# A fused transformer layer on eight cores: one order per engine for the first stage and the attention, with free-floating query projections

### What does this kernel compute?

```python
xn = layernorm(x)                                  # x: 4 x 4096 x 1024
# attention: 16 heads, 64 plain + 32 rotary dims, keys and values from a latent of 256
q   = concat(heads(xn @ Wq, 64), rope(heads(xn @ Wqr, 32)))
lat = xn @ Wkvd
k   = concat(heads(lat @ Wku, 64), broadcast(rope(xn @ Wkr)))
v   = heads(lat @ Wvu, 64)
s   = where(causal, q @ k.T / sqrt(96), -inf)
m   = max(s, axis=-1)
att = exp(s - m) / (sum(exp(s - m)) + exp(lobo_log)) @ v @ Wo
# feed-forward: 4096 wide, inputs rounded to 1/256, piecewise-linear GELU on 33 points
h   = round256(xn @ w1 + b1)
ffn = round256(round256(pwl_gelu(h)) @ w2 + b2)
out = x + att + ffn
```

### Which lines change?

The barrier between the first stage and the attention goes. One model, `program_orders`, lays down a list for each engine from the first load to the last head, in which items of both stages stand mixed; the first stage's products now go through the attention's own three passage banks and two ring slots. The normalisation's scaling moves from VectorE to ScalarE, and the rotary sums from VectorE to GpSimd. Buffers of the first stage are moved to where the attention's first two heads don't write; later buffers wait for `front_over`. In the first stage only pair 0 of the plain queries is projected; the other 28 projections (7 pairs by 4 blocks) wait for one load of 3.5 MB, issued when the first stage is over. They are no longer put in fixed places of the score stream: they stand in a queue of their own (`late`), and the model takes one where its start plus 0.09 us is below that of the next ring item plus 0.06, the next score unit plus 0.08 and the next value product plus 0.1. The feed-forward stage is as before, but the first loads of w1 wait also for the last query projection.

```diff
--- before.py
+++ after.py
...
+def front_items():
+    slabs = [q for s in range(8) for q in (("lat", s, 0), ("lat", s, 1), ("kr", s))]
+    heads = [q for b in range(4) for q in (("q", b), ("rope", b, 0))]
+    pair = [q for i in range(8) for q in (("key", 0, i), ("value", 0, i))]
+    return ([("tr", t) for t in range(32)], slabs, heads, pair, [("rope", b, 1) for b in range(4)],
+            [("query", p, b) for p in range(1, 8) for b in range(4)])
...
-    late = [("query", pair, b) for pair in range(1, 8) for b in LATE]
-    out = late[:12] + [("value", 0, i) for i in range(8)]
-    late = late[12:]
...
-        if late and U % 3 == 2:
-            out.append(late.pop(0))
...
+        if k in PASSAGE:
+            n = len(order["passage"])
+            if n >= 3:
+                need.append(("read", order["passage"][n - 3]))
+        elif k != "pv":
+            n = len(order["ring"])
+            if n >= 2:
+                need.append(("slot", order["ring"][n - 2]))
...
+        elif k == "query":
+            need.append(("load", "late", 0))
...
+        elif k == "st":
+            h, qb, cut, _ = units[q[1]]
+            need += [("std", 31), ("load", "const", 0)]
+            if h == 0:
+                need.append(("read", ("key", 0, max(kt for kt, _, _ in cut) // 4)))
+            if cut[0][0] == 0 and qb % 2 == 0:
+                need.append(("m", h, qb // 2))
...
+        def offer(engine, queue, need, lead, *tag):
+            if queue:
+                ready = known(need)
+                if ready is not None:
+                    start = max(free[engine], ready)
+                    options.append((start + lead, len(options), start, engine, queue, tag))
+        for queue, lead in ((tiles, 0.0), (slabs, 0.02), (heads, 0.04), (rings, 0.06), (pair0, 0.3),
+                            (streams, 0.08), (ropes, -0.5 if not tiles else 0.15),
+                            (pvs, 0.1),
+                            (late, 0.09)):
+            if queue:
+                offer("pe", queue, pe_needs(queue[0]), lead)
+        if std:
+            offer("act", std, [("aggr", std[0][1])], -0.1)
...
+        _, _, start, engine, queue, _ = min(options, key=lambda o: o[:2])
+        q = queue.pop(0)
...
+    SPARE = QC[:, 1:8, :].rearrange("p a b -> p (a b)")
+    SLAB = SPARE[:, 0:6144].rearrange("p (n k c) -> p n k c", n=3, k=8)
+    WQR = SPARE[:, 6144:10240].rearrange("p (k c) -> p k c", k=8)
...
+    def front_over(e):
+        e.wait_ge(s_xn, 32)
+        e.wait_ge(s_pass, max(AT_PASS[q] for q in PASSED if q[0] in ("tr", "lat", "q")) + 1)
+        e.wait_ge(s_slot, max(AT_RING[q] for q in FILLED if q[0] in ("kr", "rope")) + 1)
+        e.wait_ge(s_free, max(AT_FREE[q] for q in EMPTIED if q[0] in ("kr", "rope")))
+        e.wait_ge(s_taken, max(AT_TAKEN[q] for q in TAKEN if q[0] in ("tr", "lat", "q")))
+        e.wait_ge(s_ks, 8)
+        e.wait_ge(s_qs, 8)
...
+        def key_sum(s):
+            e.wait_ge(s_free, AT_FREE["kr", s])
+            e.tensor_tensor(KA[0][64:96, s * 512:(s + 1) * 512], CSK[64:96, 0, :],
+                            CSK[64:96, 1, :], ALU.add).then_inc(s_ks, 1)
...
+        def scale(t):
+            e.wait_ge(s_nb, t + 1)
+            if t >= 5:
+                e.wait_ge(s_pass, AT_PASS["tr", t - 5] + 1)
+            e.activation(xnt[:, t % 5, :], xtile[:, t % 5, :], AF.Identity,
+                         bias=mv[:, t % 5, 4:5], scale=mv[:, t % 5, 3:4]).then_inc(s_xn, 1)
...
+        for q in ORDER["pe"]:
+            if q[0] in PASSAGE:
+                passage_of(q)
+            elif q[0] == "pv":
+                weighted(q[1])
+            else:
+                ring_of(q)
...
-        e.wait_ge(s_pmm, len(PSTEPS))
-        stage_end(e, 1)
...
```

More of the change, by code:

```diff
@@ L45, in host_tables @@
     return tiles, order, tok_q, cq, sq, csk, tri, far
[L48 to L176, removed]
@@ L265, in row_of @@
     return oi - oi % 4 + (0, 2, 1, 3)[oi % 4]
[L268 to L279, removed]
+PASSAGE = ("tr", "lat", "q", "key", "value", "query", "st")
@@ new lines, in program_orders @@
+def program_orders(units, stream, items):
+    begins, ends = bounds_of_maxima(items)
+    tiles, slabs, heads, pair0, ropes, late = (list(q) for q in front_items())
+    final = {h: ("st", max(i for i, u in enumerate(units) if u[0] == h)) for h in range(H)}
+    seen = {}
+    free = dict.fromkeys(("pe", "act", "dve", "pool", "sp", "dma"), 0.0)
+    order = {k: [] for k in ("pe", "act", "dve", "pool", "sp", "passage", "ring", "taken", "emptied")}
+    sp_heads = [("qh", h, b) for b in range(4) for h in range(2)]
+    sp_rows = [("m", h, half) for h in range(H) for half in range(2)]
+    sp_planes = [("plane", 1), ("plane", 2), ("plane", 3)]
+    sp_queries = [("qh", h) for h in range(2, H)]
+    sp_keys = [("kh", p, half) for p in range(1, 8) for half in range(2)]
+    sp_sums = [("y", p) for p in range(7)]
+    pool_first = [("load",) + q + (t,) for q, t in LOADS]
+    pool_after = [("second",), ("load", "late", 0, None)]
+    x_left = [("x", t) for t in range(32)]
+    stats, aggr, std, recip, bias, scale = ([(k, t) for t in range(32)] for k in
+                                            ("stats", "aggr", "std", "recip", "bias", "scale"))
+    reads, slots, copies, adds, invs = [], [], [], [], []
+    ksums, qsums, rows, norms, pvs = [], [], [], [], []
+    rings, streams = list(items), list(stream)
+    FRONT = ([("read", ("tr", t)) for t in range(32)] + [("scale", 31)]
+             + [("pe", ("lat", 7, i)) for i in range(2)] + [("ksum", 7)]
+             + [("qsum", b, g) for b in range(4) for g in range(2)])
@@ L281, in streamed @@
     def streamed(*widths):
         return sum(w / 2350 + 0.0026 for w in widths)
[L284 to L292, removed]
-        if h % 2 == 0 and h >= 2:
-            sp_plan.append(("y", h))
@@ L493, in attention_order, with keys_needed, pe_time @@
-    for _ in range(4):
-        advance_sp()
-        advance_act()
-        advance_dve()
-    return pe, act, dve, pool, t_pe
-def ring_counts(items):
-    seen, out = {}, []
-    for q in items:
-        seen[q[0]] = seen.get(q[0], 0) + 1
-        out.append(seen[q[0]])
-    return out
+    def keys_needed(q):
+        return max((at + w - 1) // 512 for _, at, w, _ in q[2]), max(oi for oi, *_ in q[2]) // 4
+    def pe_time(q):
+        if q[0] == "tr":
+            return 0.48
+        if q[0] in ("lat", "kr"):
+            return 16 * streamed(256)
+        if q[0] in ("q", "query"):
+            return 8 * streamed(512)
+        if q[0] == "rope":
+            return 16 * streamed(512)
+        if q[0] == "key":
+            return 2 * streamed(512)
+        if q[0] == "value":
+            return 8 * streamed(128)
+        if q[0] == "st":
+            return streamed(*(w for _, _, w in units[q[1]][2])) + 0.056 * sum(
+                kt % 2 == 0 and kt // 2 >= 4 * units[q[1]][1] for kt, _, _ in units[q[1]][2])
+        if q[0] == "pv":
+            return sum(w for _, _, w in units[q[1]][2]) / 128 * 0.0305
+        if q[0] == "turn":
+            return 0.15
+        return sum(streamed(w) + 0.056 * (at + w == 256 * (oi + 1)) + 0.003 for oi, at, w, _ in q[2])
@@ new lines, in pe_needs @@
+    def pe_needs(q):
+        k = q[0]
+        need = []
+        if k in PASSAGE:
[6 more added lines that the diff above has]
+                need.append(("slot", order["ring"][n - 2]))
+        if k == "tr":
+            need += [("scale", q[1]), ("load", "idn", 0)]
+        elif k in ("lat", "kr"):
+            need += [("read", ("tr", t)) for t in range(4 * q[1], 4 * q[1] + 4)]
+            need += [("load", "kvd", 0), ("load", "kr", 0)]
+        elif k in ("q", "rope"):
+            need += [("read", ("tr", t)) for t in range(8 * q[1], 8 * q[1] + 8, 2)]
+            need.append(("load", "wq", 0) if k == "q" else ("load", "qr", 0))
+        elif k == "query":
+            need.append(("load", "late", 0))
+        elif k in ("key", "value") and q[1] == 0:
+            need += [("read", ("lat", q[2], 0)), ("read", ("lat", q[2], 1)),
+                     ("load", "ku" if k == "key" else "vu", 0)]
+        elif k in ("key", "value") and q[1] >= 2:
+            h = 2 * q[1] - 3
+            need.append(("pe", final[h] if k == "key" else ("pv", final[h][1])))
+        elif k == "st":
[5 more added lines that the diff above has]
+                need.append(("m", h, qb // 2))
+        elif k == "pv":
+            h, qb, cut, _ = units[q[1]]
+            need.append(("read", ("st", q[1])))
+            if cut[0][0] == 0:
+                if h or qb:
+                    need.append(("copy", 4 * h + qb - 1))
+            need.append(("read", ("value", h // 2, max(kt for kt, _, _ in cut) // 4 if h == 0 else 7)))
+        elif k == "max":
+            h = q[1]
+            if h == 0:
+                part, block = keys_needed(q)
+                need += [("read", ("key", 0, part)), ("ksum", part), ("qh", 0, block),
```

(222 more changed lines are left out.)

1188 lines of the change are left out of this document (544 added, 644 removed).

### What did one profiled run look like?

One profiled execution on the slowest core, in us unless ns is written; L12 is line 12 of the kernel. 1 busy time (PEld: TensorE's weight loads), 2 busy tenths in 40 slices (PEclk: granted clock), 3 DMA queues, 4 the chain that ended last, 5 costly groups with the idle time before them and its releaser, 6 DMA issues.

```text
span 1518.8 us, 36150 instructions; the slowest of 8 cores (1496.5 to 1518.8 us)
## 1 busy us (share of the span) xinstructions
PE 1419.0 (93%) x11296; PEld 793.5 (52%) x11296; DVE 1198.8 (79%) x1395; ACT 1074.0 (71%) x1780; POOL 191.1 (13%) x380
## 2 busy tenths in 40 slices
PE   2778899999999999999999999969999999999997
PEld 1554444456666666656666666634444444444443
DVE  4767757779998999998989999228898888888851
ACT  1442244578898998898988898957777777777710
POOL 2210100010011111111110111002320000000011
PEclk9989887779999999999999999989999999999999
DMA  6892100322434424252120100056776556665565
GB/s 163 188 235 66 32 10 1 67 41 56 82 68 82 96 54 85 41 110 40 26 41 13 44 13 17 2 173 209 228 238 202 186 190 192 194 186 188 189 206 152
DMA packets 86020, 167.30 MB, mean 110 GB/s; under 512 B 28192, under 2 KB 34496, under 8 KB 85248
## 3 DMA queue, kind: packets, MB, share of 16 engines
q1 hardware_dynamic: 65344, 104.03, 23.3%
q0 software_dynamic: 20496, 60.96, 17.8%
HBM read 154.30 MB, written 35.65 MB: 125 GB/s over the span
## 4 chain that ended last, share of the span: by engine, by line
PE 82%; DVE 6%; DMA 5%; issue 4%; ACT 1%; POOL 1%; SPq 0%; DVEq 0%; ACTq 0%; POOLq 0%
PE ps L1085 16%; PE ps L1000 16%; PE ps L1138 13%; PE ps L1111 12%; PE ps L1048 9%; PE ps L959 3%; PE ps L1071 3%; DMA xts<-xt 3%; PE ps L1028 2%; PE ps L1019 2%; PE ps L1123 2%; PE ps L969 1%; DMA wkr_sb<-wkr 1%; PE ps L1005 1%; PE ps L948 1%
## 5 line engine op out<-in xcount | busy, mean ns | idle before, releaser
L1206 ACT ACTIVATE et<-ps 128x512 bf16<-128x512 f32 x1088 | 575.7, 610 | 89.1 <-PE ps L1048 47.5
L1379 DVE TENSOR_REDUCE mx<-ps 128x1 f32<-128x1024 f32 x448 | 524.8, 1218 | 46.9 <-PE ps L1000 37.3
L1085 PE MATMUL ps<-qh,ka 115*128 115x512 bf16 (+3 forms) x1280 | 385.9, 352 | 2.5 <-DMA qh<-kr 0.7
L1000 PE MATMUL ps<-ka,qh 112*128 112x512 bf16 (+1 forms) x1152 | 335.0, 378 | 5.0 <-issue 3.0
L1111 PE MATMUL ps<-xnTq,w1c 128*128 128x512 bf16 x1024 | 244.0, 382 | 10.7 <-DMA w1c<-w1bf 10.7
L1048 PEld LDWEIGHTS ps<-va,et 128*128 128x128 bf16 x4352 | 208.9, 98 | 82.3 <-issue 17.4
L1048 PE MATMUL ps<-va,et 128*128 128x65 bf16 x4352 | 236.0, 194 | 1.0 <-ACT et L1206 1.0
L1085 PEld LDWEIGHTS ps<-qh,ka 115*128 115x128 bf16 x1280 | 121.7, 98 | 123.3 <-issue 58.2
L1111 PEld LDWEIGHTS ps<-xnTq,w1c 128*128 128x128 bf16 x1024 | 100.7, 99 | 133.5 <-issue 14.7
L1252 ACT ACTIVATE t<-ps,b1t 128x512 f32<-128x512 f32 x128 | 86.7, 679 | 109.8 <-PE ps L1111 109.8
L1274 ACT ACTIVATE g<-t,biases 128x1024 f32<-128x1024 f32 x128 | 145.5, 1137 | 0.2
(11 more groups left out here) (111 smaller groups left out, 1464.6 us busy)
## 6 DMA issues: line engine op xcount, KB each, us to landing
w1c<-w1bf SPq DMA_DIRECT2D x128, 256.0 KB, 3.6
w2c<-w2bf SPq DMA_DIRECT2D x128, 256.0 KB, 3.2
xtile<-xb SPq DMA_DIRECT2D x32, 512.0 KB, 7.0
w1bf<-w POOLq DMA_DIRECT2D x8, 1024.0 KB, 8.6
w2bf<-w POOLq DMA_DIRECT2D x8, 1024.0 KB, 8.2
xts<-xt POOLq DMA_DIRECT2D x32, 256.0 KB, 5.1
rsd<-os POOLq DMA_DIRECT2D x32, 256.0 KB, 3.9
rl<-rsd POOLq DMA_DIRECT2D x32, 256.0 KB, 4.5
```

The source lines that it names most:

```text
L1000: ins = e.matmul(bank[:, m:m + wd], QH[0:112, hd % 3, oi * 128:(oi + 1) * 128], KA[0:112, hd % 4, at + m - pos:at + m - pos + wd], start=T ...
L1085: ins = e.matmul(bank[:, at:at + w], KA[0:115, h % 4, kt * 128:(kt + 1) * 128], QH[0:115, h % 3, q0:q0 + w], start=True, stop=not own)
L1206: e.activation(weights(U)[:, 0:w], bank[:, 0:w], AF.Exp, scale=SCALE96).then_inc(s_ex, 1)
L1379: e.reduce_max(MX[:, row_of(oi), at:at + 1], slot(n), axis=AX.X).then_inc(s_mx, 1)
```

### How fast was the old version?

| | us |
|---|---|
| median of 3 runs | 1525.41 (1520.44 to 1715.7) |
| the profiled execution | 1520.33 |
| its span, slowest of 8 cores | 1518.8 (the eight: 1496.5 to 1518.8) |
| TensorE matmuls busy | 1419.0 (93%) |
| VectorE busy | 1198.8 (79%) |
| ScalarE busy | 1074.0 (71%) |
| GpSimd busy | 191.1 (13%) |

### What was predicted before the run?

The prediction took loads to bound the joint first stage and TensorE the attention: 128 + 757 + 30 = 915 us, 85 us earlier. With the feed-forward stage unchanged, it forecast 1440 us, range 1402 to 1478.

### What happened to the run time?

New time over old: 1.0252, so slower.

The changed kernel took 1563.1 us where the kernel before took 1525.4, a ratio of 1.0252 with a 95% interval of 1.0202 to 1.0301 (medians and ratio of undisturbed executions; over all of them the medians are 1626.8 and 1526.1). Run once more on another chip it gave 1561.3 us and a ratio of 1.0314 (1.0289 to 1.0338). So the change made the kernel 2.5 to 3.1% slower, and the forecast was 1440 us.

What follows compares the result with a forecast made beforehand.

Steps and rivals of the forecast that it cites:

- 915 us: End of the attention after the change, 85 us earlier than the 1000 us before.
- 26 MB at 225 GB/s: Joint first stage: bytes still to load before it ends, some 120 us, so its end was put at 128 us.
- The sum: End of the attention after the change: 128 first stage, 757 TensorE work left, 30 allowed for losses, 915 us.
- 46 us went to low clock and starting up: Kernel before, up to the attention's end: the sum gives 954 us, 1000 was measured; 30 allowed after.
- the same sum: Kernel before, end of the attention: 187 + 722 + 38 + 7 gives 954 us, where 1000 was measured.
- a term of 7 us in that sum: Kernel before: last summand of 187 + 722 + 38 + 7, which the prediction doesn't explain.
- TensorE's 45.1 us a head: Settled attention, TensorE the limit: 2412 value products in 400 us, 272 a head; 16 heads make 722 us.
- 757 us of work: TensorE after the first stage: 722 us for 16 heads, less 15.5 for head 0's maxima, plus 51 for 28 query projections.
- the queries might leave head 2 waiting: Early attention: queries give way to scores, so head 2 may wait and VectorE stand still some 20 us.
- the feed-forward stage would be unchanged: After the attention: same time as before, so the 85 us gained there carry through to 1440 us.
- The named way to the other side: Attention: fixed lists fit the chip badly, 6 us a head in 16 heads, about 1535 us; slower by over 2%: 0.02.
- a chance of 0.05: Whole kernel, all outcomes not faster by over 2%: within 2% 0.03, slower by over 2% 0.02.

Runs made afterwards that it cites:

- the cap on the lead: Kernel with all queries in one burst, plus maxima costed 0.105 us instead of 0.06 while over one head ahead, from head 3 on: 1545.7 us, 1.0232.
- the best one: Changed kernel with late queries in one burst, maxima at most one head ahead from head 3 on, and weight conversions moved: 1518.1 us, 1.0032.

### Why was the prediction wrong?

The main cause of the outcome is the pace of the settled attention. The joint lists let VectorE's maxima run ahead of the scores, at some 41 us a head (an estimate: VectorE's busy share of 456 in 500 us before, times 45.1), until they stop, for queries at heads 4 and 10 and for keys at other pairs. Meanwhile TensorE is left with scores and value products alone. That ScalarE's exponentials then set the pace is read from the traces and not tried: in the two holes of 32 and 36 us ScalarE waited only 1.1 and 0.2 us for TensorE ahead of its exponentials, where it had waited 40.4 in 500 us before. After a hole the rows of maxima are late as well (TensorE waited 11.4 us for them between 400 and 900 us). In that stretch TensorE did 4926 matmuls where the kernel before did 5521, which is 33.6 us more lost in the median over the cores, and the attention ended 48 us later. With the queries in one burst, the maxima held to one head ahead, and the weight conversions moved away from behind the rows, the joint kernel lost 3.8 us in that stretch and took 1518.1 us, 1.0032 of the kernel before, where the changed kernel on the same chip took 1561.3.

That names the loss, but not the whole miss. The prediction had the attention end at 915 us. It ended at 1024.8 on the slowest core, 110 us later, and at 978.5 with the pace restored. So some 46 us of the miss are the order of the lists, and some 64 a gain of the first stage that wasn't there even so.

Point by point:

- **That the joint first stage would end at about 128 us, paced by 26 MB at 225 GB/s.** Wrong, and this is one of the two steps that failed. The bytes were about right, but the transfers kept that rate only up to 40 us and ran at 148 GB/s at 80 to 100 us; the last rotary query product started at 158.6 us. TensorE idled 34.0 us ahead of the transposes, 19.1 of them for ScalarE's scaling. By 187 us the kernel was ahead by 10.8 us of TensorE work. It then lost some 16 us between 187 and 220 us (before 5.5 on core 4 and 1.3 on core 7): the maxima stood almost alone, at a granted clock of 0.50 between 190 and 210 us. The load of the late queries' weights was issued at 172.3 us and the transfers were over by 190, but the first such query ran at 205.6 us; why the list has it no earlier was not tried. The sum had no term for this. Which link of the chain (loads, statistics, scaling, the fixed order) sets the pace of the first stage was not tried.
- **That 46 us went to low clock and starting up before, of which 30 would remain.** This took a low clock just after the barrier (0.81 and 0.76 between 200 and 300 us) for a cost of the barrier. Only cores 4 and 5 had it, with TensorE busy all of the 40 us at 0.81; core 7 was granted 1.00 and 0.91 and ended its attention at 967.2 us, 13 us behind the same sum and not 46 (a term of 7 us in that sum has no row either). Why two cores had the lower clock no run shows.
- **That TensorE's 45.1 us a head would hold after the change.** This is the other step that failed, and the one that turned no gain into a loss. It was read from 400 to 800 us of the kernel before, where the maxima stayed about a head ahead and TensorE lost nothing, and it is a property of that order, not of the work. After the change 2640 value products in 500 us, 272 a head, make 51.5 us a head, 12 late queries among them. The sum had 757 us of work and 30 lost for the rest of the attention; 866 passed from 158.6 to 1024.8 us.
- **That the queries might leave head 2 waiting and VectorE still for some 20 us, within the range.** The mechanism was right, the place and the size were not: it came at heads 4 and 10, with 32 us without a maximum the first time. With the queries in one burst the attention ended 18 us earlier, of the 48 that the change had lost. With the queries at fixed places in the score stream it ended some 9 us earlier, at a ratio of 1.0256 where the change itself has 1.0314 on a chip of nearly the same speed. The queries' rule is therefore a part of the loss and not the main one.
- **That the feed-forward stage would be unchanged.** Right: 531.5 us after the last value product instead of 530.2, in the median over the cores.
- **The named way to the other side, lists that fit the chip badly, so that every head stalls, 6 us a head, 1535 us.** It came nearest to the outcome, and all that isn't faster got a chance of 0.05. Its 6 us are close to the 6.4 measured (51.5 less 45.1) by luck: about 2 of these are the late queries, and the rest was lost at the stops, not evenly at every head. It also took the whole gain of 85 us from the first stage as given.

A theory of the study fell on the way: that the cap on the lead would be enough by itself. It gave 1.0232, because a short lead puts the row transfers on the path, and they took some 7 us each beside a conversion. Moving the conversions without the cap gave 1.0210, with the attention 18 us later. Only both gave 1.0032. The Trainium skill, "DMA: Bandwidth & Descriptors", in "Queues, rings and completion order", says that each DMA engine goes round between the queue rows that have work, a whole packet at a time; the trace agrees in so far as a transfer of 2 KB took 7.2 us with a 1 MB conversion just issued, though how the two shared the engines wasn't measured by itself.

Left open: how the 43 us between the changed kernel and the best one are split, since the parts depend on each other; whether the cap and the move would do without the burst of queries; and whether the joint first stage can be made to gain anything, since even the best kernel ended its attention 5 us after the kernel before (976.6 and 972.0 us, medians over the cores).

### What carries over to other kernels?

A rate per head that is read where one engine never waits belongs to the order that feeds it. When a change makes a new order, ask how far each producer will run ahead, what stops it (a buffer, keys, queries), and which engine paces what remains meanwhile; a producer that runs ahead and stops can be worse than one held to the pace of the limit (here with the weight conversions moved as well). Before a slow stretch is put down to the program, look at the same stretch on the other cores. And a short transfer that a lead has hidden must be looked at again once the lead shrinks: look which large transfers are issued beside it.

### What did the runs show of the hardware that was not expected?

With the maxima held to one head ahead, a row transfer of 2 KB took 6.7 to 7.8 us in every one of the seven places between 410 and 717 us where it stood on the chain, each time with a conversion of 1 MB issued beside it. In the kernel with the conversions moved and the maxima free, the key transfers of 256 KB, 3.7 us in the median between 400 and 900 us, took 8.8 to 11.7 us in the three places between 480 and 700 us where they stood on the chain, each with a conversion issued just ahead.

In the changed kernel the granted clock was 0.50, which is 1.2 GHz, between 190 and 210 us; TensorE had been busy 2.8 of the 5 us from 185 to 190 and 3.0 of the next 5. Pairs of maxima matmuls took 1.01 us there and 0.59 us at full clock. The Trainium skill, "TensorE: Matmul & The Clock Gate", in "Part 1: The HAM clock gate (the "warmup" mystery)", has the clock depend on how busy TensorE has been of late, and this stretch agrees. Cores 4 and 5 of the kernel before don't: between 200 and 240 us core 4 was granted 0.81 with TensorE busy 40.0 of 40 us, core 7 1.00 in the same execution.
